# TensorE's order in three segments of a graph-attention kernel: one tile scored at a time between weighing and adding up

## The chip, the cores and the metric

The kernel runs on the 8 cores of one Trainium2 chip, cores 0 to 3 on one die and 4 to 7 on the other. Each core has its own 1024 rows of the 8192 and all 8192 entities; nothing is exchanged. The metric is the device time of the slowest core in microseconds. Every core has a TensorE (PE), a VectorE (DVE), a ScalarE (ACT), a GpSimd (POOL) and a SyncE (SP), each working through its own queue in program order.

## What is computed

```python
Wh = item_embs @ W;  We = entity_embs @ W
scores = (Wh @ a1)[:, None] + (We @ a2)[None, :]
e = jnp.where(scores > 0, scores, 0.2 * scores)
e = jnp.where(adj > 0, e, NEG_BIG)
attention = jax.nn.softmax(e, axis=1)
h = elu(attention @ entity_embs + item_embs)
out = layernorm(x + h)
```

Here item_embs is x (8192 x 64), adj is an 8192 x 8192 integer matrix with few ones, and there are 64 features.

## The kernel before

A core holds its scores transposed: entities on the partitions, its 1024 rows along the free axis. 127 entities make a tile, and partition 96 of every tile is kept for a guard, a bound by row that is subtracted ahead of the exponential. There are 65 tiles, numbered 0 to 64, in six segments of 2, 7, 8, 10, 15 and 23 tiles (`SEGMENTS`). The second segment holds tiles 2 to 8, the third 9 to 16, the fourth 17 to 26; the fifth begins with tile 27. Each segment has a guard of its own and its own running sums, which are put on one scale at the end.

All adjacency transfers are issued by GpSimd at the start, in 28 pieces (`PIECES`, L423), and land in order of tiles until about 117 us. For one tile the work is:

- VectorE turns the adjacency into a code (`find_code`, L885) and takes the running maximum over the tiles of a segment (`find_largest`, L901; `fold_largest`, L909).
- ScalarE writes relu of the scores to a PSUM slot (`relu`, L473). For about one tile in ten of segments 3 and 4 VectorE does this work instead, later, in `make_expo` (L943).
- TensorE adds the coded mask to the slot (`score`, L639, one 128x512 matmul for each half of the 1024 columns). For the first tiles of a segment it adds the guard row in a matmul of its own (`add_row`, L651); for the rest the row has been put into the mask. `ROWS_TOGETHER` puts the rows of two tiles that are scored together behind both scores.
- ScalarE takes the exponential into a buffer in SBUF (`exponential`, L480, or L483 for the tiles that VectorE prepared).
- TensorE weighs the entities by it (`weigh`, L665) and, for a pair of tiles, adds up the denominators (`add_up`, L679). Both are float32 matmuls; the profile shows each of these as two.

The PSUM slots are three (`Z_SLOTS`), handed out in turn by the list `USES`. Between the tiles stand other uses: `turn_largest` (L609) transposes the folded maximum of the next segment, from which VectorE makes the guard (L921 to L929); `spread_beta` (L617) brings the guard back; `turn_acc` (L717) transposes the sums of the segment before. ScalarE writes the relu of the tile three uses ahead right behind each exponential, so a score waits for the exponential that frees its slot and for the relu behind it. `turn_largest` for the third, fourth and fifth segment stands behind tiles 6, 13 and 21.

TensorE's order is written out by the loop of L741. Without the split it scores two tiles, weighs up to two tiles back and adds up each pair that is weighed: `weigh_until(scored - LAG)`. The other branch, L744 to L754, is there in the kernel but no segment takes it:

```python
if q == scored and SPLIT[SEG[q]]:
    score(q, u)
    if by_row(q):
        add_row(q, u)
    scored += 1
    if ENDS_PAIR[q]:
        weigh_only(q - SLOT[q] % 2)
    else:
        add_up_weighed()
```

Of the kernel before, what the change touches and what calls it, by code (L numbers as in the profile page):

```python
# [41 lines left out]
JOIN_AT = 13  # L42
ENT_SUM_AT = 60
LAG = 2
SPLIT = [False, False, False, False, False, False, False, False, False]
COPIED_TILES = [0, 1, 0, 0, 0, 0, 0, 0, 0]
ROWS_TOGETHER = True
ADDED_PAIRS = [[], [], [], [], [1], [0, 1, 2, 3, 4, 7]]
# [19 lines left out]
def build_program(n_rows, n_entities, n_features):  # L68
# [82 lines left out]
    with ExitStack() as ctx:  # L151
# [410 lines left out]
        def _(pe):  # L562
# [62 lines left out]
            def score(k, u):  # L625

                s, slot = SEG[k], u % Z_SLOTS

                if COPIES[s] and k == FIRST[s] + ROW_TILES[s]:
                    pe.wait_ge(row_copied[s], HALVES)  # L630
                if k == FIRST[s] + ROW_TILES[s] + COPIES[s]:
                    pe.wait_ge(beta_in[s], 16 * HALVES)

                if BY_ACT[k]:
                    pe.wait_ge(relu_made, NTH[k] + 1)
                else:
                    wait_slot_free(pe, u)
                for half in range(HALVES):
                    mm = pe.matmul(z[:, slot, half], score_weights[:],  # L639
                                   mask[:, k, half_cols(half)], start=not BY_ACT[k], stop=True, skip_group_check=True)  # L640
                if not by_row(k):
                    mm.then_inc(z_made, 1)
# [98 lines left out]
            for u, (kind, q) in enumerate(USES):  # L741
                slot = u % Z_SLOTS
                if kind == TILE:
                    if q == scored and SPLIT[SEG[q]]:  # L744
                        score(q, u)
# [420 lines left out]
```

## Time and profile before

| | us |
|---|---|
| three runs | 190.57, 190.62, 192.33 |
| median | 190.62 |
| the profiled execution, its own time | 192.26 |
| its span on the slowest core (core 5) | 190.6 |
| spans of the eight cores | 189.9 to 190.6 |
| TensorE busy in that span | 149.4 (78%) |
| VectorE busy | 138.3 (73%) |
| ScalarE busy | 132.3 (69%) |

The span runs from the first to the last instruction of a core; 1.7 us of the profiled execution lie around it. The shares are averages over stages: TensorE has little to do up to 35 us and in the last 13 us, and is nearly always busy between. A number in square brackets behind an instruction of the timeline is how long its engine stood idle before it, with what ended that. "x4" is a count of instruction records in one row; in the rows of the profile a float32 matmul counts twice, in the rows of the order once.

### The profile page before, as it was taken

The numbers are of one execution on the slowest core, as the hardware profiler recorded it, in microseconds if no ns is written. First come the engines' busy times: TensorE is split into PE (matmuls) and PEld (weight loads), VectorE is DVE, ScalarE is ACT, GpSimd is POOL, SyncE is SP. The second block draws the span as 40 slices with busy tenths as digits, with TensorE's granted clock in tenths as the row PEclk, the third lists the DMA queues.
The fourth block names the chain that finished last, engine by engine and source line by source line (L and its number), as shares of the span: only waits on it lengthen the run. The fifth ranks groups of instructions, "written<-read, shape, count | busy, mean of one in ns | idle before, by whom it ended". The sixth has DMA issues, their size and how long they took to land.

```text
span 190.6 us, 2923 instructions; the slowest of 8 cores (189.9 to 190.6 us)
## 1 busy us (share of the span) xinstructions
PE 149.4 (78%) x793; PEld 41.7 (22%) x793; DVE 138.3 (73%) x268; ACT 132.3 (69%) x137; POOL 38.1 (20%) x62
## 2 busy tenths in 40 slices
PE   0405362699889977998999979999999999999700
PEld 0103211112322232223221222131232222222300
DVE  3297676476498979997799599751727369999494
ACT  3001552685899779987889789989979989692210
POOL 7995000200000000000000110000378872400000
PEclk9999999999999999999999999999999999999965
DMA  3999999999999999999999997001169999920001
GB/s 35 230 156 175 170 274 175 166 173 165 163 174 180 163 174 158 169 181 162 175 164 171 168 162 244 6 0 13 52 280 180 194 201 193 183 45 3 0 2 55
DMA packets 7018, 27.33 MB, mean 143 GB/s; under 512 B 1026, under 2 KB 1114, under 8 KB 5978
## 3 DMA queue, kind: packets, MB, share of 16 engines
q0 software_dynamic: 6048, 24.38, 71.9%
q1 hardware_dynamic: 810, 2.76, 5.7%
q8 instruction: 7, 0.11, 0.2%
q14 instruction: 9, 0.07, 0.1%
q10 hardware_dynamic: 144, 0.00, 0.0%
HBM read 36.49 MB, written 0.26 MB: 193 GB/s over the span
## 4 chain that ended last, share of the span: by engine, by line
PE 54%; DVE 16%; DMA 12%; issue 9%; ACT 5%; POOL 1%; DVEq 1%; ACTq 0%; POOLq 0%
PE acc L665 25%; PE z L639 13%; DMA mask<-adj 12%; PE acc_den L679 9%; DVE largest L901 4%; ACT probs L480 3%; PE z L651 2%; DVE mask L885 2%; PE z L609 2%; PE acc_den L696 2%; ACT z L473 2%; DVE t_raw L833 2%; DVE largest L829 2%; DVE t_max L921 1%; DVE largest L909 1%
## 5 line engine op out<-in xcount | busy, mean ns | idle before, releaser
L473 ACT ACTIVATE z<-s_row,t 128x1024 f32<-128x1024 f32 x45 | 50.2, 1115 | 8.5 <-DVE t_max L921 5.7
L665 PE MATMUL acc<-probs,ent_sb 128*64 128x512 f32 x200 | 51.7, 627 | 0.0
L480 ACT ACTIVATE probs<-z,t 128x1024 f32<-128x1024 f32 x38 | 41.4, 1105 | 7.3 <-PE z L651 5.3
L639 PE MATMUL z<-mask,score_weights 128*128 128x512 bf16 x130 | 37.8, 396 | 4.4 <-ACT z L473 3.9
L885 DVE TENSOR_SCALAR mask<-mask,w_col 128x1024 bf16<-128x1024 bf16 x65 | 28.4, 481 | 7.6 <-DMA mask<-adj 7.4
L901 DVE TENSOR_TENSOR largest<-largest,mask 128x2048 bf16<-128x2048 bf16 (+1 forms) x23 | 26.4, 1148 | 0.6 <-DVE mask L885 0.3
L679 PE MATMUL acc_den<-probs,pick 128*6 128x512 f32 x168 | 23.0, 604 | 0.0
L943 DVE SCALAR_TENSOR_TENSOR probs<-s_row,t_neg,z 128x1024 f32<-128x1024 f32 x12 | 15.3, 1276 | 7.4 <-PE z L639 7.4
L639 PEld LDWEIGHTS z<-mask,score_weights 128*128 128x128 bf16 x130 | 9.4, 99 | 37.7 <-issue 34.0
L665 PEld LDWEIGHTS acc<-probs,ent_sb 128*64 128x64 f32 x200 | 11.8, 139 | 24.6 <-issue 24.6
L483 ACT ACTIVATE probs<-probs,t_col 128x1024 f32<-128x1024 f32 x12 | 13.7, 1143 | 4.2 <-DVE probs L943 4.1
L943 DVE SCALAR_TENSOR_TENSOR mask<-s_row,t_neg,z 128x1024 f32<-128x1024 f32 x8 | 10.1, 1275 | 8.8 <-PE z L639 8.6
L442 POOL DMA_DIRECT2D mask<-probs x2 | 1.1, 530 | 73.9 <-ACT probs L480 71.6
L665 PE MATMUL acc<-mask,ent_sb 128*64 128x512 f32 x60 | 15.1, 609 | 0.0
L423 POOL DMA_DIRECT2D mask<-adj x28 | 15.0, 669 | 0.2 <-issue 0.2
L921 DVE TENSOR_REDUCE t_max<-z 128x8 f32<-128x1024 f32 x6 | 7.3, 1224 | 9.6 <-PE z L609 9.6
L419 POOL TENSOR_TENSOR largest<-largest,ent_sb 128x320 f32<-128x320 f32 x11 | 13.3, 1207 | 0.0
L526 ACT ACTIVATE s_row<-z 128x1024 f32<-128x1024 f32 x1 | 1.0, 1026 | 15.4 <-PE z L593 15.4
L483 ACT ACTIVATE mask<-mask,t_col 128x1024 f32<-128x1024 f32 x8 | 9.2, 1145 | 3.3 <-DVE mask L943 3.2
L609 PE MATMUL z<-ident_bf,largest 128*128 128x128 bf16 x48 | 4.5, 248 | 7.9 <-DVE largest L909 7.9
L829 DVE TENSOR_TENSOR largest<-ent_sb,wa 128x1024 f32<-128x1024 f32 (+2 forms) x5 | 5.1, 1023 | 3.6 <-DMA ent_sb<-ent 3.3
L480 ACT ACTIVATE mask<-z,t 128x1024 f32<-128x1024 f32 x7 | 7.7, 1101 | 0.1
(118 smaller groups left out, 130.0 us busy)
## 6 DMA issues: line engine op xcount, KB each, us to landing
mask<-adj POOLq DMA_DIRECT2D x9, 512.0 KB, 46.6
mask<-adj POOLq DMA_DIRECT2D x4, 1024.0 KB, 60.5
mask<-mask POOLq DMA_DIRECT2D x8, 512.0 KB, 5.3
mask<-adj POOLq DMA_DIRECT2D x3, 1280.0 KB, 67.7
mask<-probs POOLq DMA_DIRECT2D x6, 512.0 KB, 8.0
mask<-adj POOLq DMA_DIRECT2D x10, 256.0 KB, 60.7
mask<-adj POOLq DMA_DIRECT2D x2, 768.0 KB, 58.2
ent_sb<-ent SPq DMA_DIRECT2D x1, 1216.0 KB, 12.0
```

What stands on the lines that cost most here:

```text
L419: nc.gpsimd.tensor_tensor(ent_parts, before, ent_sb[:, k:k + CHUNK, :], ALU.add).then_inc(ent_added, 1)
L423: pool.dma_start(mask[:, at:end, :], adj[c, :, i:i + end - at, :]).then_inc(adj_in[q], 16)
L473: nc.scalar.activation(scores(u % Z_SLOTS), s8_row[:], ACT.Relu, bias=t_8[:, k:k + 1]).then_inc(relu_made, 1)
L480: ins = nc.scalar.activation(probs_of(k), scores(slot), ACT.Exp, bias=t_2[:, k:k + 1])
L483: ins = nc.scalar.activation(probs_of(k), probs_of(k), ACT.Exp, bias=t_col[:, k:k + 1])
L639: mm = pe.matmul(z[:, slot, half], score_weights[:], mask[:, k, half_cols(half)], start=not BY_ACT[k], stop=True, skip_group_check=True)
L665: mm = pe.matmul(acc[half * F:(half + 1) * F, :], ent_sb[:, k, :], probs_of(k)[:, half_cols(half)], start=(k == FIRST[s]), stop=(k == FIRS ...
L679: mm = pe.matmul(acc_den[at:at + S, :], pick[:, s, :], probs_of(q)[:, half_cols(half)], start=(PAIR[q] == 0), stop=True, skip_group_check= ...
L885: nc.vector.tensor_scalar(mask[:, k, :], mask[:, k, :], 0.0, w_col[:, k:k + 1], ALU.is_gt, ALU.mult).then_inc(code_made, 1)
L901: nc.vector.tensor_tensor(to, before, mask[:, first:last + 1], ALU.max).then_inc(largest_made, 1)
L921: then(nc.vector.tensor_reduce(T, scores(slot).rearrange("p (b c) -> p b c", b=RB), AX_X, ALU.max))
L943: nc.vector.scalar_tensor_tensor(out=probs_of(k), in0=s8_row[:], scalar=t_neg8[:, k:k + 1], in1=scores(Z_OF[k]), op0=ALU.max, op1=ALU.add) ...
```

## The change

One table says which segments take the branch with the split. Before, none does; now the second, third and fourth do.

```diff
-SPLIT = [False, False, False, False, False, False, False, False, False]
+SPLIT = [False, True, True, True, False, False]
```

Only TensorE's order changes; the instructions of VectorE, ScalarE, GpSimd and SyncE and their order stay the same. TensorE's first rows of the second segment, from the score of tiles 4 and 5 to the maximum for the third segment, were:

```order
L639 MATMUL z<-mask,score_weights 128x512 x4
L651 MATMUL z<-beta_row,ones_bf 128x512 x4
L665 MATMUL acc<-probs,ent_sb 64x512 x4
L679 MATMUL acc_den<-probs,pick 6x512 x4
L639 MATMUL z<-mask,score_weights 128x512 x2
L665 MATMUL acc<-probs,ent_sb 64x512 x2
L609 MATMUL z<-ident_bf,largest 128x128 x8
```

The same stretch of TensorE's order now, from the score of tile 4, with the denominators of tiles 0 and 1 behind it:

```order
L639 MATMUL z<-mask,score_weights 128x512 x2
L651 MATMUL z<-beta_row,ones_bf 128x512 x2
L679 MATMUL acc_den<-probs,pick 6x512 x4
L639 MATMUL z<-mask,score_weights 128x512 x2
L651 MATMUL z<-beta_row,ones_bf 128x512 x2
L665 MATMUL acc<-probs,ent_sb 64x512 x4
L639 MATMUL z<-mask,score_weights 128x512 x2
L679 MATMUL acc_den<-probs,pick 6x512 x4
L609 MATMUL z<-ident_bf,largest 128x128 x8
```

Tiles 4 and 5 are scored apart, the denominators of a pair come behind the next tile's score, and tile 4 is no longer weighed ahead of the maximum (L609) but behind it.

The second place is the end of the fourth segment. On TensorE these rows stood there before, from the score of tiles 23 and 24 to the denominators of tiles 25 and 26 behind the score of tiles 27 and 28:

```order
L639 MATMUL z<-mask,score_weights 128x512 x4
L665 MATMUL acc<-probs,ent_sb 64x512 x4
L679 MATMUL acc_den<-probs,pick 6x512 x4
L639 MATMUL z<-mask,score_weights 128x512 x4
L665 MATMUL acc<-probs,ent_sb 64x512 x4
L679 MATMUL acc_den<-probs,pick 6x512 x4
L639 MATMUL z<-mask,score_weights 128x512 x4
L651 MATMUL z<-beta_row,ones_bf 128x512 x4
L665 MATMUL acc<-probs,ent_sb 64x512 x4
L679 MATMUL acc_den<-probs,pick 6x512 x4
```

Now TensorE has there, from the score of tile 24:

```order
L639 MATMUL z<-mask,score_weights 128x512 x2
L665 MATMUL acc<-probs,ent_sb 64x512 x4
L639 MATMUL z<-mask,score_weights 128x512 x2
L679 MATMUL acc_den<-probs,pick 6x512 x4
L639 MATMUL z<-mask,score_weights 128x512 x2
L665 MATMUL acc<-probs,ent_sb 64x512 x4
L639 MATMUL z<-mask,score_weights 128x512 x4
L651 MATMUL z<-beta_row,ones_bf 128x512 x4
L665 MATMUL acc<-probs,ent_sb 64x512 x4
L679 MATMUL acc_den<-probs,pick 6x512 x8
```

The denominators of tiles 23 and 24 have moved from ahead of the score of tiles 27 and 28 (the last L639 here) to behind it, into one group of eight with those of 25 and 26. From there on the two orders are the same.

## Rows read from the trace of the kernel before

**Rows 1.** the page's chain that ended last: shares by engine

```profile
PE 54%; DVE 16%; DMA 12%; issue 9%; ACT 5%; POOL 1%; DVEq 1%; ACTq 0%; POOLq 0%
```

**Rows 2.** stretches of core 5: length, busy by engine, clock, DMA, GB/s

```profile
49.10:68.90 19.80, 17.20 (x103) 4.56 (x101) 17.52 (x28) 17.94 (x19) 0.00 (x0) 1.00 1.05 172
68.90:89.10 20.20, 18.39 (x110) 4.89 (x111) 18.46 (x38) 16.98 (x19) 0.00 (x0) 1.00 1.02 169
...
113.60:177.10 63.50, 63.44 (x321) 16.00 (x321) 43.39 (x61) 55.08 (x55) 20.17 (x24) 1.00 0.54 122
```

**Rows 3.** timeline, core 5, TensorE, second segment: start, us, operation

```profile
35.37 1.89 PE L639 MATMUL z<-mask,score_weights 128*128 128x512 bf16 x4
...
43.16 1.04 PE L639 MATMUL z<-mask,score_weights 128*128 128x512 bf16 x4
44.13 0.60 PE L651 MATMUL z<-beta_row,ones_bf 1*128 1x512 bf16 x4
...
46.53 1.04 PE L679 MATMUL acc_den<-probs,pick 128*6 128x512 f32 x8
47.51 0.60 PE L639 MATMUL z<-mask,score_weights 128*128 128x512 bf16 x2
48.05 1.08 PE L665 MATMUL acc<-probs,ent_sb 128*64 128x512 f32 x4
49.06 0.62 PE L609 MATMUL z<-ident_bf,largest 128*128 128x128 bf16 x8
```

**Rows 4.** timeline of core 5, TensorE: the guard row of one tile alone

```profile
66.11 0.39 PE L651 MATMUL z<-beta_row,ones_bf 1*128 1x512 bf16 x2
```

**Rows 5.** timeline of core 5, VectorE: maxima folded and reduced

```profile
49.78 1.22 DVE L921 TENSOR_REDUCE t_max<-z 128x8 f32<-128x1024 f32 x1 [3.65 <-PE z L609]
...
68.11 0.68 DVE L909 TENSOR_TENSOR largest<-largest 128x1024 bf16<-128x1024 bf16 x1
...
88.26 0.69 DVE L909 TENSOR_TENSOR largest<-largest 128x1024 bf16<-128x1024 bf16 x1
```

**Rows 6.** timeline of core 5, TensorE: the same maxima transposed

```profile
68.94 0.61 PE L609 MATMUL z<-ident_bf,largest 128*128 128x128 bf16 x8 [1.17 <-DVE largest L909]
...
89.10 0.61 PE L609 MATMUL z<-ident_bf,largest 128*128 128x128 bf16 x8 [0.46 <-DVE largest L909]
```

**Rows 7.** timeline of core 5, VectorE: codes that waited for adjacency transfers

```profile
93.98 0.88 DVE L885 TENSOR_SCALAR mask<-mask,w_col 128x1024 bf16<-128x1024 bf16 x2 [0.70 <-DMA mask<-adj]
...
108.11 0.88 DVE L885 TENSOR_SCALAR mask<-mask,w_col 128x1024 bf16<-128x1024 bf16 x2 [2.02 <-DMA mask<-adj]
```

**Rows 8.** timeline of core 5, ScalarE: the exponential behind the second of them

```profile
110.27 1.15 ACT L483 ACTIVATE probs<-probs,t_col 128x1024 f32<-128x1024 f32 x1 [1.74 <-DVE probs L943]
```

**Rows 9.** timeline of core 5, TensorE: the last scores that waited

```profile
112.58 0.59 PE L639 MATMUL z<-mask,score_weights 128*128 128x512 bf16 x2 [0.62 <-ACT z L473]
113.61 0.59 PE L639 MATMUL z<-mask,score_weights 128*128 128x512 bf16 x2 [0.44 <-ACT probs L480]
```

**Rows 10.** timeline of core 7, VectorE: a code that waited for its transfer

```profile
95.19 0.88 DVE L885 TENSOR_SCALAR mask<-mask,w_col 128x1024 bf16<-128x1024 bf16 x2 [1.27 <-DMA mask<-adj]
```

**Rows 11.** timeline of core 7, TensorE, from tile 28 on

```profile
103.25 0.59 PE L639 MATMUL z<-mask,score_weights 128*128 128x512 bf16 x2 [0.86 <-ACT z L473]
...
107.15 1.04 PE L639 MATMUL z<-mask,score_weights 128*128 128x512 bf16 x4
...
113.00 1.09 PE L639 MATMUL z<-mask,score_weights 128*128 128x512 bf16 x4
```

**Rows 12.** timeline of core 4, TensorE: the score of tile 28

```profile
102.69 0.59 PE L639 MATMUL z<-mask,score_weights 128*128 128x512 bf16 x2 [0.86 <-ACT z L473]
```

**Rows 13.** one stretch of core 7, columns as in group 2

```profile
103.20:177.00 73.80, 73.72 (x375) 18.69 (x375) 52.97 (x75) 65.06 (x65) 21.23 (x26) 1.00 0.61 128
```

**Rows 14.** spans and clocks of two cores

```profile
core 4: 190.0 us, clock 0.979
...
core 7: 190.5 us, clock 0.981
```

## Prediction

> **What bounds the kernel now.** I began with the page's chain that ended last: TensorE holds 54% of it, VectorE 16%, the transfers 12% [rows 1]. So TensorE is the first suspect, but not alone, and the table by stretches says where. From 113.6 us to the end of the weighing TensorE is busy 63.44 of 63.50 us [rows 2]: whatever it still has to do at 113.6 sets the end. In the third and fourth segments, 49.1 to 89.1 us, it is busy 17.20 of 19.80 and 18.39 of 20.20 us, and VectorE 17.52 and 18.46 [rows 2]. The timeline shows who waits there: the maxima for the fourth and fifth segments are transposed at 68.94 and 89.10, after TensorE stood idle 1.17 and 0.46 us for VectorE's fold [rows 6], which ended at 68.79 and 88.95 [rows 5]. VectorE in turn had waited 3.65 us for the transpose at 49.06 [rows 3, 5], for which TensorE came late. From 49.78 on VectorE goes through its list with little idle time, so a fold comes as early as that start allows.
>
> Two more clocks lie above these. VectorE works through codes whose adjacency has to land first: on core 5 it stood 0.70 us for the pair at 93.98 and 2.02 us for the pair at 108.11 [rows 7]. Behind the second in VectorE's queue is the tile that it prepares for ScalarE, whose exponential so waited 1.74 us and began at 110.27 [rows 8]. ScalarE's next relu and exponential release the two scores at 112.58 and 113.61, after idle times of 0.62 and 0.44 us [rows 9]. These are core 5's last waits.
>
> Core 7 is different. Its transfer came later, at 95.19 [rows 10]; ScalarE's chain from there ends in a wait of 0.86 us ahead of the score of tile 28 at 103.25, and at 113.00 no idle time is marked [rows 11]. From 103.2 to 177 TensorE is busy 73.72 of 73.80 us [rows 13]. Core 4 has the same 0.86 us [rows 12], with a span of 190.0 against core 7's 190.5 [rows 14].
>
> **The change, part by part.** First what a group costs. Two tiles' scores take 0.97 us (43.16 to 44.13), one tile's 0.54 (47.51 to 48.05) [rows 3]. Two take 0.43 more than one, so one scored apart costs 0.54 - 0.43 = 0.11 us more. A row of the timeline is 0.07 us longer than the step to the next start (1.04 against 0.97); so the guard row costs 0.60 - 0.07 = 0.53 us for two and 0.39 - 0.07 = 0.32 for one, 0.11 more for a pair apart [rows 3, 4]. Weighing one tile takes 1.01 us (48.05 to 49.06); adding up a pair 0.98 (46.53 to 47.51) [rows 3]. Changing from one group to another is thus worth 0.11 us, and a second pair of denominators in a group about 0.98 - 0.11 = 0.87 us.
>
> *Second segment.* Two pairs are scored apart (0.22 each), and tile 4 is no longer weighed ahead of the transpose at 49.06 (1.01, rows 3). The transpose comes 1.01 - 0.44 = 0.6 us earlier. The scores at 35.37 run at half speed (1.89 us against 1.04 at 43.16, rows 3), which may double the first pair's 0.22, so the bounds are 0.35 and 0.6; I take 0.6, as the 0.11 need not double with the matmuls.
>
> *Third and fourth segments.* VectorE starts from t_max at 49.2 and its list is unchanged, so the folds end at about 68.2 and 88.3. TensorE must be there: it has again one tile less to weigh ahead of each transpose, which pays for two pairs scored apart (1.01 against 0.44), and it had 1.17 and 0.46 us to spare [rows 6]. ScalarE, which goes relu and exponential without a gap for most of it, moves with them. So the 0.6 us is carried to about 90 us. The price of the splits themselves is nothing there, as the idle time covers it; without that cover it is rival three.
>
> *The transfers.* They are issued at the start by GpSimd, and nothing in the change touches that queue. The pair at 93.98 lands when it lands: VectorE waits 0.70 + 0.6 us there, the pair at 108.11 follows with a wait of 2.02 us or more [rows 7], and the chain of rows 8 and 9 starts where it did. The gain of 0.6 us ends here. Bounds: none of it is left (transfers fixed), or all of it (where neither wait lies on the path). I take none, as the second wait is over three times the gain.
>
> *The end of the fourth segment.* The fifth is not split, so tiles 27 and 28 are scored together and the denominators of tiles 23 and 24, which stood ahead of them, now come behind, in one group with those of 25 and 26. On core 7 tile 28's score waits for ScalarE until 103.25 in any case [rows 11]. Before, the moved work lay ahead of that wait, where it cost little; now TensorE waits about 0.86 + 0.87 us with it undone, and does it afterwards, where it never idles again [rows 13]. That is +0.87 us, less the 0.05 us by which the pair of scores at 113.00 is longer than others (1.09 against 1.04, rows 3, 11): +0.8. On core 5 the same work comes ahead of idle times of 0.62 + 0.44 = 1.06 us [rows 9], which swallow it: the score at 112.58 comes 0.2 us late, the one at 113.61 waits for ScalarE as before. ScalarE should lose nothing by it, as it has relus and the copy of the sums to do in that time.
>
> *Sum.* Core 5: -0.6 + 0.6 (lost in the transfers) + 0.87 - 0.87 (idle time) = 0, a span of 190.6. Core 7: -0.6 + 0.6 + 0.8 = 190.5 + 0.8 = 191.3. Core 4: about 190.8 [rows 14]. The slowest core goes from 190.6 to 191.3. The profiled execution's own time is 192.26, 1.7 us more than its span; it would become 193.0. The median of the runs shown is 190.62, and the same +0.7 makes **191.3 us**.
>
> **One rule of the skill.** The trace shows 0.11 us of idle array whenever the stationary operand changes [rows 3]. The Trainium skill, "TensorE: Matmul & The Clock Gate", section "Step-by-step: what each phase is for", says that TensorE pulls weight loads ahead so that the next weights load while a matmul runs. By that rule the splits would cost nothing: the transpose would come 1.0 us earlier instead of 0.6, and rival three would have no price. The rows here do not bear that out for these groups.
>
> **The rivals.**
>
> 1. *The deferred denominators fall into slack on every core that matters: no change, 190.6 us, chance 0.25.* For it: core 5, the slowest, has 1.06 us of idle time behind them [rows 9]. Against it: core 7 is only 0.1 us faster and has none. It decides where the first transfer lands before about 94.5, since then tile 28 is scored without the wait.
> 2. *The kernel gets faster.* The score that comes early fills ScalarE's waits for TensorE, and the 0.6 us and with it TensorE's idle time in the fourth segment stay gained to the end. If all of 0.6 + 1.06 us is won, 189.0 us; if only 0.6, 190.0. For it: TensorE is idle 2.6 and 1.8 us in the two stretches of rows 2. Against it: VectorE is as busy as TensorE there, and both waits for transfers. It decides whether the pairs at 93.98 and 108.11 land over 0.6 us earlier than now. Chance 0.08.
> 3. *TensorE pays for every extra group.* Its order has 159 rows instead of 148; 11 x 0.11 = 1.2 us, 191.8. This needs TensorE to be the bound throughout, without the idle times of rows 6. Chance 0.12.
> 4. *The clock falls.* TensorE would idle about 1.7 us in one piece ahead of tile 28; if it then ran at 1.2 GHz instead of the granted 1.00 of 2.4 GHz [rows 2], some 4 us of work at half speed cost 2 to 4 us: 193 to 195. Idle times of 1.17 us did not do that [rows 6]. Chance 0.05.
>
> **How the numbers follow.** The forecast, 191.3, has 0.50; its own range is 190.9 to 191.7. About 1% (1.9 us) is what a measurement of this kernel can tell from no change. Slower by over 1% means above 192.5: rival four and a little of rival three, 0.07. Faster by over 1% means below 188.7: the far end of rival two, 0.03. The rest, 0.90, is within 1%. The range from 190.0 to 192.2 takes in no change, the small gain and every group paid.
>
> **What would show each step.** The transpose of the third segment's maximum stands 0.4 to 0.6 us earlier, counted from the guard's spread ahead of tile 2, and VectorE's wait of 3.65 us falls to 3.0. The transposes for the next two segments keep an idle time on VectorE and come as much earlier. VectorE's wait for the transfers near 94 and 108 grows by as much. Ahead of tile 28 TensorE waits longer, over 1 us, and the group of denominators behind it takes 1.83 us; on cores like 7 all later work is 0.8 us late. The prediction is wrong if the gain is still there behind 108 us, if tile 28 is scored without a wait on all cores, or if rows at half speed appear between 50 and 170 us.

## The result, and the profile after

The changed kernel takes 192.91 us (median of 191.99, 192.60, 193.21 and 194.71) against 190.59 us for the kernel before (190.41, 190.57, 190.62 and 192.33). The ratio of the means is 1.0112, with a 95% interval of 1.0078 to 1.0146. It is slower by 1.1%, clear of the noise, and above the range of 190.0 to 192.2 us. The profiled execution was the longest, 194.71 us, with a span of 193.2 us on core 6; the profiled one of before was a long one too, 192.26 us. Rows of busy time and of the chain, from its page:

```profile
PE 151.6 (78%) x793; PEld 42.2 (22%) x793; DVE 139.2 (72%) x268; ACT 132.3 (69%) x137; POOL 38.4 (20%) x62
...
PEclk9999999999999999999996999999999999999955
...
PE 48%; DVE 21%; issue 11%; DMA 11%; ACT 4%; another core or an unknown queue 1%; DVEq 1%; POOL 1%; ACTq 0%; POOLq 0%
```

TensorE's share of the chain fell from 54% [rows 1] to 48% and VectorE's rose to 21%. The line of granted clocks has a 6 in its 22nd slice, 101 to 106 us. The cores, which before lay between 189.9 and 190.6 us, have drifted apart (spans and clocks of all cores after):

```profile
core 0: 189.4 us, clock 0.974
core 1: 189.2 us, clock 0.984
core 2: 189.0 us, clock 0.975
core 3: 188.9 us, clock 0.983
core 4: 190.0 us, clock 0.976
core 5: 191.8 us, clock 0.976
core 6: 193.2 us, clock 0.969
core 7: 188.9 us, clock 0.982
```

Cores 3 and 7 end at 188.9 us, 1 us below any core of the profile before; core 6 ends 4.3 us later than they do. The slowest core decides. The 1 us is not all the change's: the adjacency pair for which VectorE waits near 107 us was there at 107.4 to 108.1 us in the profile before and at 104.6 to 106.5 us in this one. Where both kernels were run on one chip, neither the fastest nor the middle core is ahead of the kernel before (full_again below).

**The gain is where it was forecast.** TensorE's timeline on core 6 in the second segment (start, duration, line, operation):

```profile
41.04 0.60 PE L639 MATMUL z<-mask,score_weights 128*128 128x512 bf16 x2
41.58 0.39 PE L651 MATMUL z<-beta_row,ones_bf 1*128 1x512 bf16 x2
41.89 1.04 PE L679 MATMUL acc_den<-probs,pick 128*6 128x512 f32 x8
42.87 0.61 PE L639 MATMUL z<-mask,score_weights 128*128 128x512 bf16 x2
...
47.11 0.62 PE L609 MATMUL z<-ident_bf,largest 128*128 128x128 bf16 x8
```

One tile's score takes 0.54 us to the next start and its guard row 0.31, as in [rows 3, 4]; a lone pair of denominators 0.98. The transpose at 47.11 is no longer preceded by the weighing of tile 4. On core 5, counted from the second segment's transposes of 31.36 (31.37 before), it stands at 48.27 against 49.06 [rows 3]. That is 0.78 us earlier, against 0.6 forecast. The other 0.2 is luck: before, the last group at half speed was the eight denominators at 41.76 (1.40 us to the next start, where 0.98 is usual), now it is the score at 41.98 (0.76 instead of 0.54).

**The gain is carried.** The next two transposes, on core 6:

```profile
66.98 0.61 PE L609 MATMUL z<-ident_bf,largest 128*128 128x128 bf16 x8 [1.81 <-DVE largest L909]
...
87.15 0.61 PE L609 MATMUL z<-ident_bf,largest 128*128 128x128 bf16 x8 [1.42 <-DVE largest L909]
```

Before, they stood at 68.94 and 89.10 on core 5; now they stand there at 68.16 and 88.33. TensorE waits longer for VectorE's folds than the 1.17 and 0.46 us of [rows 6]. The stretches of core 5 that answer to [rows 2] (length; busy time of TensorE, its weight loads, VectorE, ScalarE and GpSimd; granted clock, DMA share, GB/s):

```profile
49.10:68.20 19.10, 16.67 (x93) 3.92 (x91) 17.43 (x28) 17.37 (x18) 0.00 (x0) 1.00 1.06 177
68.20:88.30 20.10, 18.57 (x110) 4.85 (x111) 18.47 (x38) 17.19 (x18) 0.00 (x0) 1.00 1.02 170
```

VectorE has 17.43 us of work where it had 17.52, so the fold still sets the pace and TensorE idles.

**The waits for transfers**, VectorE on core 6:

```profile
93.60 0.88 DVE L885 TENSOR_SCALAR mask<-mask,w_col 128x1024 bf16<-128x1024 bf16 x2 [2.28 <-DMA mask<-adj]
...
106.23 0.88 DVE L885 TENSOR_SCALAR mask<-mask,w_col 128x1024 bf16<-128x1024 bf16 x2 [0.53 <-DMA mask<-adj]
```

On core 5 the first wait is 1.53 us, where it was 0.70 [rows 7], longer by the gain as forecast. The second, 2.02 us there, is only 0.35 us on core 5 and 0.53 on core 6.

**Tile 28.** TensorE on core 6, and behind it two stretches with the granted clock:

```profile
99.41 0.59 PE L639 MATMUL z<-mask,score_weights 128*128 128x512 bf16 x2
101.65 0.59 PE L639 MATMUL z<-mask,score_weights 128*128 128x512 bf16 x2 [1.65 <-ACT z L473]
...
102.86 3.44 PE L665 MATMUL acc<-probs,ent_sb 128*64 128x512 f32 x8
106.22 1.90 PE L679 MATMUL acc_den<-probs,pick 128*6 128x512 f32 x16
```

```profile
103.00:106.00 3.00, 3.00 (x8) 0.62 (x8) 2.71 (x4) 2.62 (x3) 0.00 (x0) 0.51 1.03 166
106.00:110.00 4.00, 4.00 (x28) 1.04 (x28) 1.61 (x3) 2.72 (x3) 0.00 (x0) 1.00 1.04 178
```

TensorE waits 1.65 us at tile 28, where [rows 11] had 0.86. Then its granted clock is 0.51 of 2.4 GHz: the 1.2 GHz level. The eight weighing matmuls take 3.44 us instead of 1.94. From 106 us the clock is 1.00 again, and the group of denominators takes 1.84 us to the next start, as forecast (1.83). The Trainium skill, "TensorE: Matmul & The Clock Gate", section "Why this matters for your kernels", warns of idle gaps between bursts of matmuls, which put the engine back to its low clock, and means longer gaps than these. The trace agrees on the effect and not on the length: 1.65 us of idle time on core 6 and 1.37 us on core 5 were enough, while core 2 kept its clock behind 1.32 us.

**The last segment.** A second loss, which the prediction did not have. TensorE and then VectorE on core 6:

```profile
168.42 1.02 PE L639 MATMUL z<-mask,score_weights 128*128 128x512 bf16 x4 [1.44 <-ACT z L473]
```

```profile
157.63 1.36 DVE L1023 TENSOR_SCALAR den_seg<-no_edge 128x8 f32<-128x8 f32 x1
...
161.84 2.71 DVE L1028 TENSOR_TENSOR mask<-mask,scale 128x512 f32<-128x512 f32 x2
...
164.47 1.27 DVE L943 SCALAR_TENSOR_TENSOR mask<-s_row,t_neg,z 128x1024 f32<-128x1024 f32 x1
```

The same places on core 7, which has no such wait:

```profile
155.16 0.46 DVE L1023 TENSOR_SCALAR den_seg<-no_edge 128x8 f32<-128x8 f32 x1
...
158.46 1.28 DVE L1028 TENSOR_TENSOR mask<-mask,scale 128x512 f32<-128x512 f32 x2
...
159.97 1.28 DVE L943 SCALAR_TENSOR_TENSOR mask<-s_row,t_neg,z 128x1024 f32<-128x1024 f32 x1 [0.23 <-issue]
```

Two of VectorE's instructions last longer on core 6: 1.36 us instead of 0.46, and 2.71 instead of 1.28. The tile of L943 behind them comes 6.8 us after L1023 instead of 4.8, and ScalarE and TensorE wait for it. GpSimd on core 6 shows what ran beside them:

```profile
157.18 0.88 POOL L446 DMA_DIRECT2D mask<-probs  x1 [1.73 <-DMA mask<-mask]
157.78 1.17 POOL L419 TENSOR_TENSOR largest<-largest,ent_sb 128x320 f32<-128x320 f32 x1
...
162.21 1.17 POOL L419 TENSOR_TENSOR largest<-largest,ent_sb 128x320 f32<-128x320 f32 x1
```

GpSimd's sums of the entities (L419) start at 157.78 and 162.21 and end at 158.95 and 163.38. VectorE's small scaling (L1023) ends at 158.99, and the pair of L1028, which begins at 161.84, lasts beyond 163.38. On core 7 GpSimd's sum began earlier:

```profile
153.81 0.88 POOL L446 DMA_DIRECT2D mask<-probs  x1 [0.92 <-DMA mask<-mask]
154.42 1.16 POOL L419 TENSOR_TENSOR largest<-largest,ent_sb 128x320 f32<-128x320 f32 x1
```

It ends at 155.58, and L1023, which began at 155.16, ends with it at 155.62, having stood for a shorter time. The sum on core 7 starts 32.3 us after the last segment's transposes (122.15); on core 6 the sum at 157.78 starts 33.2 us after them (124.62), since the accumulating transfer that GpSimd waits for ended 0.9 us later. The Trainium skill, "SBUF — State Buffer", section "Who interferes with whom", says that VectorE and GpSimd share a pair of ports under a lock held for a whole instruction, where VectorE's instruction has two inputs in SBUF (as L1028) or runs in a mode that uses both ports. The trace agrees in that L1023 ends with L419. The pair of L1028 is 1.43 us longer, more than the 1.17 us of the one sum beside it. The last transposes of the program come 1.8 us late on such a core (57.7 us after the last segment's L609 instead of 55.9).

**The ledger**, from the score of tile 28 to the end of the span:

```
core of kernel   tile 28 at   span    from there to the end
7 before         103.25       190.5   87.25
4 before         102.69       190.0   87.31
7 after          100.83       188.9   88.07   +0.8 denominators
5 after          102.08       191.8   89.72   and 1.65 half clock
6 after          101.65       193.2   91.55   and 1.8 late wait
```

88.07 + 1.65 + 1.8 = 91.52, against 91.55 measured. The 1.65 is the stretch from tile 28's score to the last segment's transposes: 22.97 us on core 6 (to 124.62) against 21.32 on core 7 (to 122.15). On cores 0 and 4 the late wait is there too (1.47 and 1.44 us of idle time). The ledger begins at tile 28; what the change cost ahead of it is shown under den_ahead.

A half clock also appears near 68 us on cores 0, 2 and 4, behind the wait of about 1.8 us for the fold. It is worth 0.67 us: from the fourth to the fifth segment's transposes 20.84 us on core 0 (66.30 to 87.14), 20.17 on core 3 (67.93 to 88.10).

### The profile page after: what moved, and what is told of

Its sections match the earlier page's. It is cut to its first block, busy times and chain, and to the rows that moved or that the text cites. A ratio compares the mean times of both kernels' runs of the same rounds, so it can differ in the third digit from the quotient of the medians.

```text
span 193.2 us, 2923 instructions; the slowest of 8 cores (188.9 to 193.2 us)
## 1 busy us (share of the span) xinstructions
PE 151.6 (78%) x793; PEld 42.2 (22%) x793; DVE 139.2 (72%) x268; ACT 132.3 (69%) x137; POOL 38.4 (20%) x62
## 4 chain that ended last, share of the span: by engine, by line
PE 48%; DVE 21%; issue 11%; DMA 11%; ACT 4%; another core or an unknown queue 1%; DVEq 1%; POOL 1%; ACTq 0%; POOLq 0%
PE acc L665 22%; PE z L639 11%; DMA mask<-adj 11%; PE acc_den L679 8%; DVE largest L901 4%; DVE mask L885 2%; PE z L651 2%; DVE t_max L921 2%; ACT z L473 2%; PE z L609 2%; ACT probs L480 2%; DVE t_raw L833 2%; PE acc_den L696 2%; DVE largest L829 2%; DVE probs L943 1%
## 5 line engine op out<-in xcount | busy, mean ns | idle before, releaser
L665 PE MATMUL acc<-probs,ent_sb 128*64 128x512 f32 x200 | 53.0, 643 | 0.2 <-ACT probs L483 0.2
L639 PE MATMUL z<-mask,score_weights 128*128 128x512 bf16 x130 | 38.5, 397 | 4.0 <-ACT z L473 3.7
L679 PE MATMUL acc_den<-probs,pick 128*6 128x512 f32 x168 | 22.4, 593 | 0.0
L943 DVE SCALAR_TENSOR_TENSOR probs<-s_row,t_neg,z 128x1024 f32<-128x1024 f32 x12 | 15.3, 1275 | 9.5 <-PE z L639 9.5
L639 PEld LDWEIGHTS z<-mask,score_weights 128*128 128x128 bf16 x130 | 9.1, 98 | 40.7 <-issue 37.4
L943 DVE SCALAR_TENSOR_TENSOR mask<-s_row,t_neg,z 128x1024 f32<-128x1024 f32 x8 | 10.1, 1276 | 9.4 <-PE z L639 9.2
L419 POOL TENSOR_TENSOR largest<-largest,ent_sb 128x320 f32<-128x320 f32 x11 | 13.0, 1178 | 0.0
L609 PE MATMUL z<-ident_bf,largest 128*128 128x128 bf16 x48 | 4.5, 248 | 10.0 <-DVE largest L909 10.0
L651 PE MATMUL z<-beta_row,ones_bf 1*128 1x512 bf16 x40 | 8.4, 436 | 0.0
```

Source lines behind the costliest of these rows:

```text
L419: nc.gpsimd.tensor_tensor(ent_parts, before, ent_sb[:, k:k + CHUNK, :], ALU.add).then_inc(ent_added, 1)
L639: mm = pe.matmul(z[:, slot, half], score_weights[:], mask[:, k, half_cols(half)], start=not BY_ACT[k], stop=True, skip_group_check=True)
L651: mm = pe.matmul(z[:, slot, half], ones_bf[at:at + 1, :], beta_row[at:at + 1, s % 2, :], start=False, stop=True, skip_group_check=True)
L665: mm = pe.matmul(acc[half * F:(half + 1) * F, :], ent_sb[:, k, :], probs_of(k)[:, half_cols(half)], start=(k == FIRST[s]), stop=(k == FIRS ...
L679: mm = pe.matmul(acc_den[at:at + S, :], pick[:, s, :], probs_of(q)[:, half_cols(half)], start=(PAIR[q] == 0), stop=True, skip_group_check= ...
L943: nc.vector.scalar_tensor_tensor(out=probs_of(k), in0=s8_row[:], scalar=t_neg8[:, k:k + 1], in1=scores(Z_OF[k]), op0=ALU.max, op1=ALU.add) ...
```

## The experiments

Edits are against the changed kernel unless said otherwise. Spans are those of the profiled execution; ratios are to the kernel before on the same chip. Ratios are of means, times are medians. The kernel before had a median of 191.03 us for the first four, 192.68 for the next four, and 191.24 for the last four. The three groups were run on three chips, so a median is compared with the one before of its own group.

**One segment at a time.** The second segment alone:

```diff
-SPLIT = [False, True, True, True, False, False]
+SPLIT = [False, True, False, False, False, False]
```

> Only the second segment is split. Theory A (the early transpose is gained and kept; what the full change loses is TensorE's clock, which halves after an idle time of about 1.7 us): the transpose for the third segment's maximum comes 0.6 to 1.1 us earlier, the idle time ahead of the fourth segment's transpose stays at 1.2 us, no stretch at half speed between 50 and 170 us on any core, time 189.6 to 190.0 against 190.6, ratio 0.995 to 0.997. Theory B (my forecast: the gain is lost in the waits for transfers near 94 and 108 us): the same transpose is early, but the ratio is 1.000.

190.91 us, ratio 0.9991 [0.9971, 1.0011]. No half clock behind 60 us, an idle time of 0.87 us at most at tile 28 and of 1.14 ahead of the fold's transposes, no late wait. Two of its cores:

```profile
core 6: 187.0 us, clock 0.982
core 7: 189.7 us, clock 0.979
```

Seven cores end at 186.9 to 188.3 us. Core 7 ends at 189.7, and its transfer is late; VectorE there:

```profile
93.99 0.88 DVE L885 TENSOR_SCALAR mask<-mask,w_col 128x1024 bf16<-128x1024 bf16 x2 [1.94 <-DMA mask<-adj]
94.78 1.27 DVE L943 SCALAR_TENSOR_TENSOR probs<-s_row,t_neg,z 128x1024 f32<-128x1024 f32 x1
```

How much of the early transpose arrives shows against the kernel before on the same chip. Taking of each execution the middle of its eight cores, the median is 188.2 us against 188.5 before; of the slowest core, 189.3 against 189.4. So of some 0.8 us gained at 48 us about 0.3 arrives on a usual core and hardly any on the slowest.

The third segment alone (`[False, False, True, False, False, False]`):

> Only the third segment is split. Theory A (idle time of TensorE costs it its clock): the idle time ahead of the fourth segment's transpose grows from 1.17 us to about 1.8, as in the full change, and on some cores a stretch of about 3.4 us at half speed follows near 68 us; it costs such a core about 0.7 us, since VectorE bounds that stretch: ratio 1.000 to 1.006. Theory B (the extra groups and the moved denominators cost, the clock does not matter): no half speed, ratio 1.000 to 1.001.

191.84 us, ratio 1.0043 [1.0027, 1.0060]. The half clock at 68 us, on six of eight cores; TensorE on core 0:

```profile
68.51 0.61 PE L609 MATMUL z<-ident_bf,largest 128*128 128x128 bf16 x8 [2.20 <-DVE largest L909]
...
70.44 3.06 PE L665 MATMUL acc<-probs,ent_sb 128*64 128x512 f32 x8
```

This edit frees TensorE without giving VectorE an earlier start, so all of it becomes idle time ahead of the fold. The wait of 2.20 us is followed by a weighing of 3.06 us instead of 1.94. The half clock is the smaller part of the loss: from these transposes to the guard rows of tiles 27 and 28 (L651) cores 6 and 7, which kept their clock, take 33.88 and 33.87 us and the six others 34.27 to 34.58, where undisturbed cores of seg2_only take 33.01 us. The 0.87 us that all eight pay has another cause, shown under den_ahead.

The fourth segment alone (`[False, False, False, True, False, False]`):

> Only the fourth segment is split. Theory A (clock): ahead of tile 28 TensorE idles 1.6 us or more on cores whose transfer came late, then runs about 3.4 us at half speed; such a core ends 1.7 + 0.9 us late, about 193; ratio 1.008 to 1.014. Theory B (only the moved denominators cost): no half speed, slowest core 0.8 us later, ratio 1.002 to 1.005.

192.71 us, ratio 1.0083 [1.0060, 1.0106]: three quarters of the loss of the whole change, without a half clock in its profile. The late wait of the last segment stands on five of eight cores; TensorE on core 0:

```profile
166.46 1.02 PE L639 MATMUL z<-mask,score_weights 128*128 128x512 bf16 x4 [1.41 <-ACT z L473]
```

**The denominators of tiles 23 and 24 back ahead of tile 27's score**, with all three segments split:

```diff
                     elif q == scored:
+                        if q == FIRST[SEG[q]] and q > 0 and SPLIT[SEG[q] - 1]:
+                            add_up_weighed()
```

> The full change, but the denominators of tiles 23 and 24 are added up ahead of the score of tiles 27 and 28 again. Theory A (clock): the idle time ahead of tile 28 falls below 1 us, no half speed there, only near 68 us; all cores end at 188.5 to 189.7 on the measure by which the undisturbed cores of the full change end at 188.9; ratio 0.993 to 0.998. Theory B (transfers bound, deferral is the only loss): ratio 1.000.

191.18 us, ratio 1.0004 [0.9991, 1.0017]. No late wait on any core, no half clock at tile 28, a half clock near 68 us on two. seg4_only, on the same chip, has 1.0083, so the moved denominators carry the late wait and with it its loss.

One cost of the split is left in den_ahead. The tile that is no longer weighed ahead of a fold's transposes is weighed behind them. TensorE on core 2 of den_ahead and on core 3 of seg2_only, from the fifth segment's transposes to the guard rows of tiles 27 and 28:

```profile
87.36 0.61 PE L609 MATMUL z<-ident_bf,largest 128*128 128x128 bf16 x8 [1.42 <-DVE largest L911]
...
89.09 1.94 PE L665 MATMUL acc<-probs,ent_sb 128*64 128x512 f32 x8
...
101.08 0.60 PE L651 MATMUL z<-beta_row,ones_bf 1*128 1x512 bf16 x4
```

```profile
86.71 0.61 PE L609 MATMUL z<-ident_bf,largest 128*128 128x128 bf16 x8 [0.47 <-DVE largest L909]
...
88.70 1.08 PE L665 MATMUL acc<-probs,ent_sb 128*64 128x512 f32 x4
...
99.55 0.60 PE L651 MATMUL z<-beta_row,ones_bf 1*128 1x512 bf16 x4
```

Ahead of the fold TensorE only idles longer (1.42 us for 0.47), and behind it, where it is the bound, it needs 13.72 us instead of 12.84. These 0.88 us are about what the second segment gains. In the changed kernel the same stretch takes 12.75 us on core 3 (88.10 to 100.85), as 0.98 us of denominators has gone from it and comes behind tile 28.

**Only that move**, in the kernel before, nothing split:

```diff
-                        weigh_until(scored - LAG)
+                        weigh_only(scored - LAG)
+                        if scored != FIRST[4]:
+                            add_up_weighed()
```

> The kernel before with one move alone: the denominators of tiles 23 and 24 behind the score of tiles 27 and 28, in one group with those of 25 and 26. Nothing is split. If this move is what the full change and the fourth segment's split lose by: TensorE is idle 1.3 us or more ahead of tile 28 on cores whose transfer is late, a score group near 165 us waits 1.4 us for ScalarE on some cores (the tail that seg4_only and the full change showed on 8 of 16 cores and the others never), ratio 1.003 to 1.010. If the splits themselves are to blame: no such wait, ratio 1.000 to 1.004 (at most the 0.87 us moved).

197.48 us, ratio 1.0219 [1.0153, 1.0285]: more than the whole change. In medians it is 4.8 us above the kernel before, in means 4.3. TensorE on core 1:

```profile
102.75 0.59 PE L639 MATMUL z<-mask,score_weights 128*128 128x512 bf16 x2 [1.65 <-ACT z L473]
...
104.03 3.36 PE L665 MATMUL acc<-probs,ent_sb 128*64 128x512 f32 x8
```

Five cores have the half clock at tile 28 and five the late wait. Core 5 had the same idle time of 1.65 us and kept its clock. Core 7, the slowest, has both losses, and its clock was low from 103 to 111 us: from the guard rows at 103.21 to the next transposes it takes 24.07 us, where core 7 of the changed kernel takes 20.79. No early transpose pays for anything here.

**GpSimd's sums of the entities early**, all before the last segment's additions, so that they can't stand beside VectorE's work there:

```diff
+            for _ in range(7):
+                sum_tiles(ent_tiles_left.pop(0))
             for k in ADDED:
                 if SEG[k] == S - 1:
                     add_probs(k)
```

> The full change with seven of GpSimd's twelve entity sums moved ahead of its denominator transfers of the last segment, so that none runs beside VectorE near 155 to 163 us. If the late wait of 1.4 us comes from GpSimd and VectorE working at once (an L1028 multiply took 1.35 us instead of 0.68 there, the L1023 one 1.3 to 1.4 instead of 0.45): no core shows that wait, no L1028 is over 0.8 us, cores end 1.8 us earlier than those that had it; what is left is the half speed behind tile 28, ratio 1.000 to 1.008. Rival (the wait comes from the accumulating transfers themselves): the wait stays on some cores.

194.02 us, ratio 1.0063 [1.0041, 1.0085]; on the same chip the whole change was not run. The late wait is gone from all eight cores, and VectorE's pair lasts 1.28 us; core 6:

```profile
160.28 1.28 DVE L1030 TENSOR_TENSOR mask<-mask,scale 128x512 f32<-128x512 f32 x2
```

(L1030 is L1028 of the changed kernel.) VectorE's small scaling (L1023 there, L1025 here) takes 0.16 to 0.17 us. So it is GpSimd's sum that makes these instructions long. The slowest core here, 2, has the other loss: VectorE waits 3.41 us for a transfer, TensorE 1.65 us at tile 28, and half clocks follow this wait and the one for the fold near 68 us.

**The waits filled**, six matmuls of zeros into the denominators ahead of the fourth segment's transposes (near 68 us) and of tile 28's score. This adds work:

```diff
+            def fill(n, k):
+                for i in range(n):
+                    pe.matmul(acc_den[0:S, :], zeros_bf[:], mask[:, k, half_cols(i % 2)],
+                              start=False, stop=True, skip_group_check=True)
...
+                    fill(6, FIRST[s] - LEADS[s - 1])
...
+                            if q + i == FIRST[4] + 1:
+                                fill(6, q)
```

> The full change with six matmuls of zeros into the denominators put into each of TensorE's two long waits: ahead of the fourth segment's transpose and between the scores of tiles 27 and 28. If idle time is what halves the clock: no stretch at half speed between 50 and 170 us on any core; cores without a late transfer pay up to 1.3 us at tile 28, cores with one nothing; the late wait near 165 us may stay; ratio 1.002 to 1.009. Rival (the half speed has another cause, as the load of the other cores): half speed still shows on some cores.

196.31 us, ratio 1.0188 [1.0162, 1.0214]. At tile 28 it does what it should; core 6:

```profile
101.30 1.46 PE L606 MATMUL acc_den<-mask,zeros_bf 128*6 128x512 bf16 x6
...
103.76 1.94 PE L672 MATMUL acc<-probs,ent_sb 128*64 128x512 f32 x8
```

No core has a half clock near 68 us or behind tile 28, and the weighing takes 1.94 us. It is still slower: the late wait stands on five cores, and three have a half clock between 87 and 95 us, at waits of 2.44 to 3.21 us for the next fold, where nothing was filled in. The late wait is therefore not a consequence of the half clock.

**VectorE's two tiles ahead of the codes that wait.** The second segment split alone, and VectorE prepares tiles 23 and 30 before it stands for the transfer:

```diff
-                    towards_guard(last_step[s] + -(-(k + 1 - here) * steps // (there - here)))
+                    towards_guard(last_step[s] + -(-(k + 1 - here) * steps // (there - here))
+                                  - (2 if k in (22, 29) else 0))
```

> Only the second segment split, and VectorE prepares tiles 23 and 30 ahead of the two codes whose adjacency lands near 94 and 107 us, instead of behind them. If late transfers cap the slowest core's gain (theory of the forecast): tile 28 is scored without or with a shorter wait on all cores, all cores end within 188.5, ratio 0.988 to 0.996. Rival (the cap lies in VectorE's total work or in ScalarE): ratio 0.997 to 1.000.

191.77 us, ratio 0.9960 [0.9945, 0.9975]. Core 1, VectorE:

```profile
92.31 1.28 DVE L943 SCALAR_TENSOR_TENSOR probs<-s_row,t_neg,z 128x1024 f32<-128x1024 f32 x1 [0.84 <-PE z L639]
94.73 0.88 DVE L885 TENSOR_SCALAR mask<-mask,w_col 128x1024 bf16<-128x1024 bf16 x2 [1.14 <-DMA mask<-adj]
```

The tile is prepared 2.4 us before the transfer lands, not 0.8 behind it, and what stands behind it in VectorE's queue no longer waits for the transfer. On all eight cores tile 28 is then scored without a marked wait. Core 7 has a half clock near 68 us behind a wait of 2.72 us for the fold, so this loss can come without a split of the third segment.

**The change again, on a third chip**, no edit:

> The full change once more, beside the mended versions on one chip. Theory A (the denominators moved behind tile 28 are what it loses by: half speed after that wait, and the late wait of 1.4 us): ratio 1.008 to 1.015, again both signs on some cores. Rival (the first measurement was one chip's peculiarity): ratio 1.000 to 1.005.

192.86 us, ratio 1.0091 [1.0059, 1.0124]. The spans are 188.1 to 191.1 us, with the late wait on two cores and the half clock near 68 us on six; none at tile 28. Over the executions on this chip the fastest core ends at 188.1 us in the median against 187.9 for the kernel before, the middle one at 189.2 against 188.9, the slowest at 191.2 against 189.7: no kind of core is ahead.

**All three mends together**: den_ahead, VectorE's order and the early sums.

> The full split with three mends: the denominators of tiles 23 and 24 ahead of tile 28 again, seven entity sums of GpSimd moved early, and VectorE's tiles 23 and 30 ahead of the codes that wait for transfers. Theory A: no late wait, no half speed behind tile 28, tile 28 scored with little wait, ratio 0.990 to 0.996; half speed near 68 us on some cores keeps it from being lower. Rival (splitting costs TensorE groups and ScalarE order that the mends don't give back): ratio 0.998 to 1.003.

191.18 us, ratio 0.9991 [0.9977, 1.0004]. No late wait, no wait at tile 28, one core with a half clock near 68 us; its spans are 187.5 to 189.6 us. On the same chip the unmended change has 1.0091. With everything mended the splits of all three segments are level with the kernel before, no better. What is left is the 0.88 us of den_ahead: undisturbed cores take 13.72 us from the transposes near 88 us to the guard rows here as well.

**VectorE's order alone**, nothing split:

> No segment split; only VectorE's tiles 23 and 30 ahead of the waiting codes. If the gain of the second segment's split and the earlier preparation of tiles are separate: about 0.999 to 1.000, since without the early transpose TensorE itself is the bound from 90 us on undisturbed cores, and only cores with a late transfer gain. Rival (all of the 0.4% came from the preparation): ratio 0.995 to 0.997.

190.87 us, ratio 0.9983 [0.9969, 0.9997].

**Second segment split, VectorE's order, early sums**:

> Second segment split, VectorE's two tiles first, and the entity sums early. Theory A: the late wait never occurred with this order, so the sums change nothing: the same 0.994 to 0.997 as without them. If VectorE's multiplies near 160 us hold back more than is seen: 0.990 to 0.994.

190.23 us, ratio 0.9954 [0.9938, 0.9970], spans 187.0 to 188.7 us: the lowest ratio measured, 1.0 us below the kernel before on that chip. Against expo_unsplit it is 0.64 us shorter, close to the gain of the early transpose. The early sums differ too; no late wait was seen in any kernel without the moved denominators.

## Why the prediction failed, step by step

- **Price of a group and the transpose of the second segment: right.** Rows after show the same steps of 0.54 and 0.31 us, so the price of a group is paid. The prediction's words "whenever the stationary operand changes" go too far: on core 5 before, eight weighing matmuls, with the weights of two tiles, take 1.86 us (44.67 to 46.53), 0.85 more than the four of one tile (1.01, [rows 3]), which is just four more matmuls (two are worth 0.43). The 0.11 us comes with each change of group. The transpose is 0.78 us earlier on core 5, not 0.6, by luck at the end of the half speed.
- **"VectorE's wait of 3.65 us falls to 3.0": wrong.** It is 4.01 us on core 5, as VectorE's own work ahead of it came 1.14 us earlier (44.11 to 42.97) and the transposes only 0.78.
- **"So the 0.6 us is carried to about 90 us": right for VectorE's folds, wrong for TensorE.** The step took the tile that is no longer weighed ahead of the folds as work saved ("which pays for two pairs scored apart") and put the price of the splits there at nothing. The weighing is done behind the fold instead, and TensorE has that much more to do by tile 28: 0.88 us in den_ahead, 0.87 in seg3_only. It is about what the early transpose gains. The longer wait for the fold (1.8 us, from 1.17) also brought the half clock near 68 us on three cores.
- **"The gain of 0.6 us ends here", at the transfers: right for the slowest core, mostly right for the others.** In seg2_only hardly any of it reaches the slowest core and 0.3 us the middle one; with VectorE's two tiles ahead of the transfers the gain is back (expo_first, expo_sums). The size of the second wait, on which the step rested ("over three times the gain"), was chance: 2.02 us on core 5 before, 0.35 there after. A landing time is not a constant: the pair at 108.11 was there at 107.4 to 108.1 us in the one execution and at 104.6 to 106.5 in the other.
- **"The end of the fourth segment", +0.8 us on cores like 7: the term was right and the step failed.** The ledger gives 88.07 against 87.25 us, +0.82. But the sum stopped there. The idle time that the step worked out (0.86 + 0.87 us, measured 1.65 on core 6 and 1.37 on core 5) let the clock fall on these two cores, which cost 1.65 us each. That was rival four, priced at 2 to 4 us of lost time and given 0.05. The ground against it, that 1.17 us "did not do that", says nothing of 1.65 us: it bounds the risk from one side. The prediction's own sign of being wrong, rows at half speed between 50 and 170 us, came.
- **What no step had: the late wait in the last segment, 1.8 us.** den_ahead takes it away and den_behind and seg4_only bring it, so the moved denominators cause it; sums_early takes it away with the move still there, so GpSimd's sums beside VectorE are its last link. It was seen on 20 of 40 cores in the five kernels with the move and the sums at their old place, and on none of 48 in the six that lack the move. Why the move makes an accumulating transfer near 155 us end 0.9 us later is open; nothing was run on it.
- **Rivals.** One (no change) and two (faster) did not happen to the slowest core. Three, every group paid at 191.8 us, falls: den_ahead has nearly the same groups and stands at 1.0004. Four happened, on some cores of some executions; in full_again the clock held at tile 28 and the time was much the same, so the half clock is a part of the loss and not all of it.

How the slowdown shares out is not settled to a tenth. In the profiled execution the slowest core has 0.8, 1.65 and 1.8 us of losses behind tile 28 and an earlier tile 28 against them, but the mix changes with each execution. What is shown is that the loss hangs on the denominators: with the 0.98 us put back ahead of the wait, den_ahead has neither the late wait nor the half clock at tile 28 and stands at 1.0004. It stands there, and not below 1, because the weighing moved behind the folds takes about as much as the second segment gains.

## What to carry to other kernels

Work ahead of a wait is nearly free, and the same work behind the wait costs its own length, where the engine is the bound there, and lengthens the idle time, which can then cost the clock. When a regrouping defers work, look at every wait that it is moved past: here tile 28's, and the folds' for the weighing. Bound the risk of an idle time from both sides; that a shorter one was harmless is one side only. Where eight cores wait for transfers, a gain ahead of the wait reaches the end in part, and hardly in the time, which the latest core sets, so give the waiting instruction nothing to hold up behind it, as in expo_first.

## What the hardware showed that was not expected

- Idle times of 1.37 to 3.21 us were followed by the 1.2 GHz level on some cores and not on others, in one execution: in den_behind six cores waited 1.65 us at tile 28 and five of them fell; in sums_early one with 1.65 fell and another with 1.65 did not. No idle time up to 1.32 us behind 60 us did it, nor did the waits of 1.41 to 1.43 us near 88 us and of up to 1.48 us near 165 us, so its length alone does not decide.
- An instruction as small as 128x8 on VectorE took 1.36 us beside GpSimd's sum of 128x320, 0.46 where the sum had begun earlier, and 0.17 in sums_early, where none ran beside it. The sum's later start by 0.9 us became 1.8 us of the last segment.
- The same queued pieces were there between 104.4 us (core 3 of seg2_only) and 109.5 us (core 2 of sums_early), on different chips. In one execution the eight cores lay up to 3.1 us apart (sums_early, 106.4 to 109.5).
